# Rebuilding a dense attention and its two normalisations inside a fused four-layer decoder kernel

## What was changed

- Scores: one 64x64 block per batch, with even and odd batches in the two halves of the partitions, so that the maximum, the shift and the exponential of four tiles are one 128x256 instruction each instead of two of 64x256. The probabilities' transposes fall from 4 to 2 per half; the result's products are 64-row blocks.
- The layer gate 3 is multiplied into the context rows early, on POOL.
- The RMS norm of a LayerNorm's output uses one root, of var·(1+eps)+eps², taken from `x` directly; `norm_scale` is applied in the copy of the transposes.
- LayerNorms 2, 6 and 7: ACT scales the first four tiles, DVE the last four; the FFN's sums are added and the statistics taken half by half.
- ACT splits each half of the transposed tile right behind its copy; DVE takes the first low part before the router's work and the second inside it; the 4 matmuls of zeros ahead of the last FFN go.
- The gated LayerNorm 7 is added to `x` by POOL during the last expert pair, instead of by DVE at the end.

```diff
@@ PE: last attention
             for half in range(2):
                 transposes_of_x(6, x_norm, half)
-            for half in range(2):
-                keep_warm(2 - 2 * half, 2)
+                keep_warm(3, 2)
                 pe.wait_ge(xT_ready, NT * 6 + 4 * half + 4)
                 for i in range(4):
-                    t = 4 * half + i
-                    last = mm(bank[half][:, i * P:(i + 1) * P], xT[:, t * P:(t + 1) * P], ctxT[:, t * P:(t + 1) * P])
+                    for p2 in range(2):
+                        b = slice((8 * half + 2 * i + p2) * S, (8 * half + 2 * i + p2 + 1) * S)
+                        last = mm(bank[half][p2 * S:(p2 + 1) * S, i * S:(i + 1) * S], xT[:, b], ctxT[:, b])
...
-            keep_warm(4, 4)
@@ ACT
+            def first_half_normed(n, dst, roots):
+                act.wait_ge(shift_ready, (2, 6, 7).index(n) + 1)
+                for t in range(4):
+                    act.activation(dst[:, t, :], x_tok[:, t, :], ACT.Identity, scale=roots[:, t:t + 1],
+                                   bias=shift[:, t:t + 1]).then_inc(xn_ready, 1)
...
+                    if n == 7:
+                        split_x(2, half)
...
-                for half in range(2):
-                    rows = slice(half * S, (half + 1) * S)
-                    ins = act.activation(p3[rows, 4 * g:4 * g + 4, half * S:(half + 1) * S],
-                                         s3[rows, 4 * g:4 * g + 4, :], ACT.Exp, scale=float(1.0 / np.sqrt(D)))
-                ins.then_inc(p3_ready, 1)
+                act.activation(p3[:, 4 * g:4 * g + 4, :], s3[:, 4 * g:4 * g + 4, :], ACT.Exp, scale=float(1.0 / np.sqrt(D)))\
+                    .then_inc(p3_ready, 1)
...
@@ POOL
+                    pool.tensor_tensor(dst[:, ts], var_eps[:, ts], minus_half[:, ts], ALU.pow).then_inc(rstd_ready, 4)
+                    if half == 0:
+                        pool.wait_ge(rstd_ready, NT * n + 4)
+                        pool.tensor_tensor(shift[:, ts], minus_mean[:, ts], dst[:, ts], ALU.mult).then_inc(shift_ready, 1)
...
+                    for t in range(NT):
+                        pool.tensor_scalar(x_tok[:, t, :], x_tok[:, t, :], growth[:, t:t + 1], shift[:, t:t + 1], ALU.mult, ALU.add)\
+                            .then_inc(x_grown, 1)
...
-                link(pool.tensor_tensor(var_eps[:, ts], rstd[:, ts], rstd[:, ts], ALU.mult))
-                link(pool.tensor_tensor(var_eps[:, ts], var_eps[:, ts], mv[:, ts, 1], ALU.mult))
-                link(pool.tensor_scalar(var_eps[:, ts], var_eps[:, ts], LN_EPS, None, ALU.add))
-                pool.tensor_tensor(rstd_rms[:, ts], var_eps[:, ts], minus_half[:, ts], ALU.pow).then_inc(rstd_ready, 4)
@@ DVE
+            def spread(n, half):
+                ts = slice(4 * half, 4 * half + 4)
+                dve.wait_ge(mv_ready, NT * n + 4 * half + 4)
+                factor, extra = (1.0 + LN_EPS, LN_EPS * LN_EPS) if n == 7 else (1.0, LN_EPS)
+                v.tensor_scalar(minus_mean[:, ts], mv[:, ts, 0], -1.0, None, ALU.mult)
+                v.tensor_scalar(var_eps[:, ts], mv[:, ts, 1], factor, extra, ALU.mult, ALU.add).then_inc(spread_ready, 1)
...
-                if f == 2:
-                    add_normed()
...
+                    if f < 2:
+                        n = (2, 6)[f]
+                        dve.wait_ge(out_added, 2 * f + half + 1)
+                        statistics(n, x_tok, half)
+                        spread(n, half)
...
-                    link(v.tensor_scalar(m3[:, ts], m3[:, ts], gates[:, 3:4], None, ALU.mult))
...
-                    v.scalar_tensor_tensor(x_rms[:, t, :], x_norm[:, t, :], rstd_rms[:, t:t + 1], ns_row[:, :],
-                                           ALU.mult, ALU.mult).then_inc(xn_ready, 1)
...
-            top2_router(2, 4, 1, (0, 1))
+            split_x(2, 0)
+            top2_router(2, 4, 1, (), lambda n: split_x(2, 1) if n == 0 else None)
```

More of the change, by code:

```diff
@@ L62 @@
 L_N = L_ODD + 2
-ROWS_N = 24 + D + 4 * D
-FEATURE_N = 24 + 16 + 4 * D + 32
+ROWS_N = 24 + 4 * D
+FEATURE_N = 24 + 16 + 4 * D + 32 + 1
 OPENING_W = 5
@@ L250, in build @@
         rstd_rms = sb("rstd_rms", [P, NT])
+        minus_mean = sb("minus_mean", [P, NT])
+        shift = sb("shift", [P, NT])
+        growth = sb("growth", [P, NT])
         stat_junk = sb("stat_junk", [P, D])
@@ L354, in build @@
         s3 = rot_tmp[:, :].rearrange("p (t k) -> p t k", t=NT)
-        p3 = comb_row[:, 2, :].rearrange("p (t k) -> p t k", t=NT)
-        p3T = dead_values(0, 1024).rearrange("p (t q) -> p t q", t=NT)
+        p3 = dead_values(3072, 512).rearrange("p (t k) -> p t k", t=NT)
+        p3T = dead_values(0, 512).rearrange("p (k q) -> p k q", k=4)
         m3 = sb("m3", [P, NT])
@@ L410, in build @@
         v3_ready = sem("context_values_ready")
+        spread_ready, shift_ready, ctx_scaled = sem("variances_ready"), sem("shifts_ready"), sem("context_rows_scaled")
+        x_grown = sem("normed_x_added")
         sel_ready, sel_psum, sel_copied, count_psum, place_ready = (sem(n) for n in (
@@ L495, in _ @@
             sp.dma_start(we1[:, :, :], a["L1_ffn_W_experts"].rearrange("e d f -> d e f")).then_inc(ld_late, 16)
-            sp.dma_start(ctx_tok[:, :, 0:D], tok(a["ctx_1024"])).then_inc(ld_ctx, 16)
+            for r in range(2):
+                for p2 in range(2):
+                    sp.dma_start(ctx_tok[r * S:(r + 1) * S, p2::2, 0:D],
+                                 a["ctx_1024"].rearrange("(k r p) s d -> r p s k d", k=4, r=2)[r, p2]).then_inc(ld_ctx, 16)
             states = ffn_states()
@@ L608, in transposes_of_x @@
             def transposes_of_x(n, src, half):
-                keep_warm(((20, 0), (20, 8))[n == 7][half], 2 if n == 7 else 0)
+                keep_warm(((20, 0), (17, 7))[n == 7][half], 2 if n == 7 else 0)
+                if n < 7:
+                    pe.wait_ge(out_added, (2, 4)[n == 6])
                 pe.wait_ge(xn_ready, NT * n + 4 * half + 4)
@@ L1189, in _ @@
                 transposes_of_x(6, x_norm, half)
-            for half in range(2):
-                keep_warm(2 - 2 * half, 2)
+                keep_warm(3, 2)
                 pe.wait_ge(xT_ready, NT * 6 + 4 * half + 4)
                 for i in range(4):
-                    t = 4 * half + i
-                    last = mm(bank[half][:, i * P:(i + 1) * P], xT[:, t * P:(t + 1) * P], ctxT[:, t * P:(t + 1) * P])
-                last.then_inc(s3_psum, 1)
+                    for p2 in range(2):
+                        b = slice((8 * half + 2 * i + p2) * S, (8 * half + 2 * i + p2 + 1) * S)
+                        last = mm(bank[half][p2 * S:(p2 + 1) * S, i * S:(i + 1) * S], xT[:, b], ctxT[:, b])
+                        if i == 3:
+                            last.then_inc(s3_psum, 1)
             for g in range(2):
-                keep_warm(6 - 4 * g, 3 - g)
+                keep_warm(1 + g, 3 - g)
                 pe.wait_ge(p3_ready, g + 1)
-                for i in range(4):
-                    last = nc.tensor.transpose(bank[2 + g][:, i * P:(i + 1) * P], p3[:, 4 * g + i, :], ident)
+                for k in range(2):
+                    last = nc.tensor.transpose(bank[2 + g][:, k * P:(k + 1) * P], p3[:, 4 * g + 2 * k:4 * g + 2 * k + 2, :], ident)
                 last.then_inc(p3T_psum, 1)
@@ L1204, in _ @@
                 pe.wait_ge(p3T_ready, g + 1)
[L1205 to L1209, removed]
+                pe.wait_ge(ctx_scaled, 1)
+                for k in range(2):
+                    for r in range(2):
+                        for p2 in range(2):
+                            rows, toks = slice(r * S, (r + 1) * S), slice(p2 * S, (p2 + 1) * S)
+                            last = mm(bank[(4, 0)[g] + r][toks, k * (D + 1):(k + 1) * (D + 1)], p3T[rows, 2 * g + k, toks],
+                                      ctx_tok[rows, 4 * g + 2 * k + p2, :])
+                            if k == 1:
+                                last.then_inc(o3_psum, 1)
             for half in range(2):
@@ L1253, in xT_halves @@
                     act.wait_ge(xT_psum, NT * n + 4 * half + 4)
-                    act.copy(xT[:, half * HALF:(half + 1) * HALF], bank[6 + half][:, :]).then_inc(xT_ready, 4)
+                    ts = slice(half * HALF, (half + 1) * HALF)
+                    if n == 7:
+                        ins = act.activation(xT[:, ts], bank[6 + half][:, :], ACT.Copy, scale=norm_scale)
+                    else:
+                        ins = act.copy(xT[:, ts], bank[6 + half][:, :])
+                    ins.then_inc(xT_ready, 4)
+                    if n == 7:
+                        split_x(2, half)
             act.wait_ge(ld_const, 16)
@@ L1439, in _ @@
             ffn(0, states[0], rows_0)
+            first_half_normed(2, x_norm, rstd)
             xT_halves(2)
@@ L1505, in _ @@
             chosen_rows(SPARSE - 1)
-            xT_halves(6)
             for slot in range(2):
                 split_up(2, 0, slot)
```

(117 more changed lines are left out.)

11 lines of the change are left out of this document (5 added, 6 removed).

## The program it belongs to

```python
def _L3_xattn_ref(key, value):            # key = layernorm(x), value = ctx_1024, per batch 64 x 128
    scale = 1.0 / jnp.sqrt(128)
    att_weights = jnp.einsum('btd,bsd->bts', key, value) * scale
    att_probs = jax.nn.softmax(att_weights, axis=-1)
    return jnp.einsum('bts,bsd->btd', att_probs, value)

def _L3_ffn_ref(x, norm_scale, ...):      # x = layernorm(x)
    ms = jnp.mean(x * x, axis=-1, keepdims=True)
    t = x * jax.lax.rsqrt(ms + EPS) * norm_scale
    return x + _moe(t, ...)               # 8 experts, top 2, swiglu
...
x = x + jnp.tanh(g_xattn[3]) * _L3_xattn_ref(_layernorm(x), ctx_1024)
x = x + jnp.tanh(g_ffn[3]) * _L3_ffn_ref(_layernorm(x), ...)
```

## Baseline

| | |
|---|---|
| median of three runs | 519.46 us (519.12 to 520.98) |
| the profiled execution's own time, its span | 519.66 us, 517.9 us |
| busy PE, DVE, ACT, POOL | 93%, 65%, 43%, 30% |
| mean granted TensorE clock | 0.983 of full speed |
| chain that ended last, by engine | PE 73%, DVE 9%, issue 6%, POOL 6%, ACT 3% |

### One profiled run, no edit

How to read it: one execution, slowest core, us unless ns; L and a number is a source line. 1 busy time by engine, 2 the same in 40 slices (tenths; PEclk the granted TensorE clock), 3 DMA queues, 4 the chain that set the end, 5 groups by cost and what they waited for, 6 DMA issues and landing times.

```text
span 517.9 us, 13645 instructions
## 1 busy us (share of the span) xinstructions
PE 481.4 (93%) x5542; PEld 365.2 (71%) x5542; DVE 339.1 (65%) x772; ACT 224.7 (43%) x503; POOL 154.5 (30%) x261
## 2 busy tenths in 40 slices
PE   8999899998999999999878999999999888999996
PEld 3677577864775446777546978888887546789885
DVE  5897376673862797888527844555534676678877
ACT  1526653303464202676745243343432416566560
POOL 4446501115652303887510111111010340112110
PEclk9999999999999999999878999999999999899999
DMA  8960004530000000000100312111201101022411
GB/s 287 318 155 14 11 14 143 154 111 1 4 3 3 1 0 3 4 4 3 43 1 1 91 43 63 57 49 51 63 27 58 41 1 40 25 72 95 140 53 51
DMA packets 29134, 29.71 MB, mean 57 GB/s; under 512 B 2176, under 2 KB 25232, under 8 KB 29072
## 3 DMA queue, kind: packets, MB, share of 16 engines
q1 hardware_dynamic: 27904, 27.18, 17.6%
q10 hardware_dynamic: 1168, 1.67, 1.1%
HBM read 28.24 MB, written 0.59 MB: 56 GB/s over the span
## 4 chain that ended last, share of the span: by engine, by line
PE 73%; DVE 9%; issue 6%; POOL 6%; ACT 3%; DMA 2%; SPq 0%; ACTq 0%; POOLq 0%; DVEq 0%
PE psum L606 70%; DVE x_tok L2087 2%; DMA wT<-in_projections 1%; POOL rstd_slot L1606 1%; DVE x_norm L1733 1%; DMA w_dn<-in_L_ffn_down_proj 1%; POOL rstd L1556 1%; PE psum L739 1%; POOL w_up_lo L1620 1%; PE psum L1065 1%; DVE hid L1875 1%; POOL shift_slot L1608 1%; POOL x_tok L1591 1%; DVE stats L1723 1%; PE psum L819 0%
## 5 line engine op out<-in xcount | busy, mean ns | idle before, releaser
L1620 POOL TENSOR_TENSOR w_up_lo<-w_up,w_up_hi 128x512 fp32r<-128x512 f32 (+1 forms) x32 | 38.7, 1209 | 204.7 <-ACT w_up_hi L1335 123.5
L606 PEld LDWEIGHTS psum<-w_dn,hid 128*128 128x128 f32 x672 | 83.2, 192 | 6.6 <-DVE hid L1875 1.1
L606 PE MATMUL psum<-w_dn,hid 128*128 128x128 f32 x672 | 85.0, 277 | 1.1 <-DVE hid L1875 0.6
L606 PE MATMUL psum<-xT_hi,w_up_lo 128*128 128x512 f32 x136 | 61.7, 453 | 4.8 <-issue 1.9
L1751 DVE TENSOR_REDUCE raw_max<-psum 128x8 f32<-128x512 f32 x64 | 41.2, 686 | 22.7 <-PE psum L606 22.7
L606 PE MATMUL psum<-xT_hi,w_up_hi 128*128 128x512 f32 x136 | 55.2, 406 | 0.0
L606 PE MATMUL psum<-xT_lo,w_up_hi 128*128 128x512 f32 x136 | 55.1, 405 | 0.0
L1312 ACT ACTIVATE probsT<-psum 128x1024 f32<-128x1024 f32 x32 | 32.8, 1024 | 43.6 <-PE psum L606 43.6
L606 PE MATMUL psum<-zero_bf 128*128 128x512 bf16 x179 | 46.7, 395 | 0.9 <-POOL zero_bf L1543 0.9
L2002 DVE TENSOR_TENSOR hid<-act_out,psum 128x512 f32<-128x512 f32 x28 | 19.2, 687 | 35.6 <-ACT act_out L1468 35.6
L1569 POOL TENSOR_TENSOR k_blk<-kT,const 128x512 f32<-128x512 f32 x24 | 24.9, 1039 | 56.8 <-PE psum L606 42.8
(11 more groups left out here) (226 smaller groups left out, 973.0 us busy)
## 6 DMA issues: line engine op xcount, KB each, us to landing
comb_row<-combine SPq DMA_DIRECT2D x15, 512.0 KB, 4.0
v_blk<-in_value_zeros SPq DMA_DIRECT2D x2, 2048.0 KB, 18.7
w_up<-in_L_ffn_w SPq DMA_DIRECT2D x32, 128.0 KB, 2.2
w_dn<-in_L_ffn_w SPq DMA_DIRECT2D x16, 128.0 KB, 2.1
w_up<-in_L_ffn_mlp_w SPq DMA_DIRECT2D x8, 256.0 KB, 2.7
hid<-in_ctx SPq DMA_DIRECT2D x2, 512.0 KB, 15.2
w_up<-in_L_ffn_gate_up_proj SPq DMA_DIRECT2D x8, 128.0 KB, 2.4
w_dn<-in_L_ffn_mlp_w SPq DMA_DIRECT2D x8, 128.0 KB, 2.1
```

Of the source, the lines that this page charges most:

```text
L606: return nc.tensor.matmul(o, l, r, start=start, stop=stop)
L1620: pool.tensor_tensor(w_up_lo[:, slot, 0:m], w_up[:, slot, 0:m], w_up_hi[:, slot, 0:m].bitcast(F32), ALU.subtract).then_inc(w_lo_ready[f], 1)
```

## Timing with the edit

Change in run time: -1.3%.

The changed kernel takes 512.21 us (median of four runs; 511.83 to 514.58) against 519.29 us before (the three runs above and a fourth of 517.39 us): 7.1 us less, a ratio of 0.9869 (95% interval 0.984 to 0.9899). The profiled execution took 512.2 us, with a span of 510.0 us instead of 517.9 us; the mean granted clock is 0.992 instead of 0.983.

A forecast was written before the change was run, and what follows sets the result against it. It took a serial chain of short DVE, POOL and ACT instructions as the limit, not TensorE. 7.9 us there and about 1.9 at the end made 9.8; less 0.9 given back, it predicted 510.5 us, range 507.5 to 514.5.

The forecast's parts named there:

- the serial stage around the last attention: From the scatter's end to the last FFN's first up projection, 29.6 us: first up projection starts 7.9 us earlier.
- The entry: Last four LayerNorm 6 tiles still normalised near 406.2; first probabilities ready near 407.8 instead of 410.87, 3.1 us.
- Behind the attention: Each half loses second root, small POOL steps, one DVE pass: last half gains about 3.2 us, tiles done near 418.8.
- The split ahead of the router: Before the last FFN: copy, split and low part no longer queue, router's softmax no longer precedes first low part: 1.6 us.
- additions at the end: At the kernel's end, 2.19 us of gated addition leave DVE, and about 1.9 us of it the path.
- LayerNorm 2 is neutral within 0.5 us: The new form of LayerNorm 2 was counted as neutral, within 0.5 us.
- POOL and DVE disturbing each other: Deduction of 0.9 us for POOL and DVE disturbing each other and a longer stretch at the lower clock.
- The clock falls: Strongest way to slower: FFN behind the stage at half speed 24 us or more, costing 12 us, ending near 522 us.

## Looking back

### Why the prediction came close, and for partly wrong reasons

The forecast was 8.9 us faster (9.8 less 0.9 us; 510.5 us), and 7.1 us were measured (512.21 against 519.29 us). **The main cause is the one it named: the serial stage around the last attention is 7.64 us shorter (21.97 instead of 29.61 us from the scatter's sums to the last FFN's first up projection; forecast 7.9).** One part at a time was undone, in a kernel that differs from the changed one only in the order of POOL's last work (below) and whose stage is the same 21.97 us: with the two roots put back, the stage is 3.32 us longer; with the old attention core, 2.12 us; with the old place of the split, 1.62 us. That is 7.06 of the 7.64 us; the parts overlap, so the sum is no exact account. The whole span may gain less than the stage: at a mean clock of 0.993 it is 509.3 us with the two roots and 508.1 us with the old attention core (one run each), against 507.0 and 507.3 us without, so 2.0 to 2.3 and 0.8 to 1.1 us more.

- *The entry is not faster, but the first four tiles reach the scores earlier, and the first probabilities come 3.1 us earlier.* The mechanism was right: the last four tiles of LayerNorm 6 are done after 6.78 us, before after 6.76. The size was off: the first exponential ends 2.27 us earlier. The first four tiles are done no sooner (5.42 us after the first addition, before 5.35): ACT starts on them 0.46 us earlier, but its four scalings take 1.65 us against 1.12 us of DVE's. PE takes their scores without waiting for the other half's transposes, and the first maximum starts 1.15 us earlier; the rest is one instruction in place of each pair.
- *Behind the attention, one root and one DVE pass less bring 3.2 us, so that the last tiles are done about 6.2 us earlier.* Right in the sum: 6.12 us, of which 3.33 us are there at the end of the attention (its last addition is done after 15.61 us instead of 18.94) and 2.79 us come behind it. The two roots put back alone cost 3.32 us, because the halves' roots queue on POOL: DVE idles 4.50 us for the second half's root instead of 1.19.
- *The split ahead of the router brings 1.6 us, all kept.* Half right: with the old place of the split put back, the first up projection comes 1.62 us later, but the third activation of its results only 0.77 us, so 0.85 us were not kept. The up projections now start before the router's exponential; ACT does the exponential, loads its table (1.28 us) and only then the first activation, and PE waits 0.89 us for it.
- *1.9 of the 2.19 us of additions at the end are on the path.* Wrong: 0.31 us at the last addition, 0.65 us at the end of the span. They lay in the shadow of PE's last 48 down matmuls (5.94 us), which end 8.32 us behind the start of the last activation in both kernels. With the eight passes back on DVE, the last addition ends 0.15 us later, and at a mean clock of 0.993 the spans are 506.7 to 507.4 us against 507.0 and 507.3. The prediction looked at DVE's row and not at what PE did in the same time.
- *LayerNorm 2 is neutral within 0.5 us.* Right: from its first addition to the activation behind the next projection it is 8.45 instead of 8.66 us.
- *0.9 us are lost to POOL and DVE disturbing each other and to the clock.* The term failed by its mechanism, and this is the largest miss. The eight passes that add the gated norm to `x`, moved to POOL, stood ahead of the split of the last up weights in POOL's queue; PE waited for that split and ran at half clock afterwards: 4.63 us. With only this order swapped, those 4.63 us are gone (52.60 us from the ninth to the last activation, before the change 52.59), and the kernel takes 508.38 us, 3.8 us less.
- *The clock falls, in the worst case for 24 us behind the stage.* The opposite was measured: from 268 to 488 us the changed kernel has no stretch at the lower clock, and the profiled run of before spends more time at it in all (mean clock 0.983 against 0.992), around 250 to 280 us and at 449 to 453 us. These stretches make up most of the 3.43 us by which the changed kernel's profiled run reaches the stage earlier (the two timelines are 0.3 us apart at 249 us and 3.5 us at 286 us) and of the 1.59 us that it gains in the first expert pairs behind it.

So the sum came out near the measured time by luck, because two errors met: the new wait and the vanished end gain took some 6 us from it, and the clock gave some 4 to 5 us back. Without the clock's share, the pieces of the two profiles are -0.2 (LayerNorm 2) - 7.64 (the stage) + 0.84 (PE's wait for the first activations) + 4.63 (the wait for POOL and the half clock behind it) - 0.65 (the end) = -3.0 us. One pair of runs at nearly the same mean clock points the same way: the run of before with 0.990 has a span of 515.4 us, the run of the changed kernel with 0.989 one of 512.4 us, 3.0 us less. It is a rough support and no proof: one pair, and the changed kernel's mean clock holds the half clock that its own wait brought.

What stays open is why the changed kernel gets fewer stretches at the lower clock. Its own code doesn't settle the ones ahead of the stage: with the two roots put back, a program that is the same up to there had 0.63 in the window from 250 to 253 us, where the changed kernel had 1.00. Behind the stage, the profiled runs with a longer stage (before; two roots, old split or old attention put back) all had such a stretch within the first expert pairs, and of the four with a stage of 22.0 us only one did. That hints at a link and shows none; no run held the clock fixed.

The Trainium skill bears on the POOL pass in one place: "SBUF — State Buffer", section "SBUF: two separate sides", says that VectorE and GpSimd take a shared pair of ports by an exclusive lock, also when a DVE operation has two SBUF inputs and the GpSimd operation reads SBUF. The trace agrees in one place: DVE's product of two SBUF tiles, 0.69 us otherwise, took 1.74 us at 486.84 us, while POOL's subtraction ran; in the kernel before, it took 1.77 us beside the same subtraction, so the change didn't bring this. It isn't the cost of the eight passes either: behind the split, they take the same 7.27 us and nobody waits.

### What to carry to other kernels

Work moved to an idle engine must be placed in its queue by what stands behind it: eight passes whose result nobody needed for another 18 us cost 4.6 us because one small subtraction that PE waited for stood behind them, and swapping the order took 3.8 us off the median. Before counting work at a kernel's end as saved, see whether the other operand of the next instruction is ready: here PE's last 5.94 us of matmuls hid all but 0.3 of the 2.19 us of additions. In a serial chain of small instructions, count the instructions, not the elements: four tiles as one 128x256 instruction instead of two of 64x256, and one root instead of two, shortened the stage by 2.1 and 3.3 us.

### What the runs showed of the hardware

An instruction over half the partitions took as long as one over all of them: 64x256 and 128x256 were both 0.42 to 0.43 us on DVE and 0.42 us on ACT.

Runs of one program differed by up to 7.5 us (509.89 to 517.39 us with the old attention) together with the mean granted clock (0.993 to 0.976), and the stretches at the lower clock fell in different places in different runs of the same instructions. Differences of a few microseconds between such kernels are to be compared at like clock.
